# A mixture-of-experts stream of 30 blocks: one loop over both sequences, results scattered by token, and another order of rounds

## What was changed

Both sequences go through one loop of 30 blocks. All blocks are scattered by token with `put_y`; the plain stores, `get_y` and its semaphores are gone, and sequence 0 is read back by `back`, too, which asks for the last six blocks of its own sequence. Four tiles of sequence 0 are finished inside the stream and four of sequence 1 after it. `PREP` spreads the eight steps of preparing sequence 1 over 12 steps instead of 8, its norm and router scaling move from DVE to POOL, and the sorting starts at step 18 instead of 13. POOL issues the scatter of sequence 1 as one run of 32 between block 4's and block 5's results, where it went out four a block before. In the rounds one group each on PE and ACT changes its order; on DVE the last stages of the second layer move one group later into one, with other stages ahead of them.

```diff
     ((MOE, 7, 3), (FRONT, 0, 0)),
-    ((MOE, 8, 3), (SSD, 2, 1), (FRONT, 1, 0)),
+    ((SSD, 2, 1), (MOE, 8, 3), (FRONT, 1, 0)),
...
     ((MOE, 3, 2), (FRONT, 4, 0)),
-    ((MOE, 4, 2), (TAIL, 0, 3), (FRONT, 5, 0)),
+    ((TAIL, 0, 3), (MOE, 4, 2), (FRONT, 5, 0)),
...
-    ((SSD, 4, 1), (MOE, 10, 3), (FRONT, 3, 0), (MOE, 2, 2)),
-    ((MOE, 11, 3), (SSD, 5, 1), (FRONT, 4, 0), (MOE, 3, 2)),
+    ((FRONT, 3, 0), (SSD, 4, 1)),
+    ((MOE, 10, 3), (SSD, 5, 1), (MOE, 2, 2), (FRONT, 4, 0), (MOE, 3, 2)),
...
-URGENT = ((MOE, 11), (SSD, 0), (SSD, 1), (SSD, 2), (SSD, 3), (SSD, 4), (SSD, 5), (SSD, 6), (TAIL, 1))
+URGENT = ((MOE, 10), (MOE, 2), (SSD, 0), (SSD, 1), (SSD, 2), (SSD, 3), (SSD, 5), (SSD, 6), (TAIL, 1))
...
 QA = 0
-QS = QA + 13
+PREP = tuple(QA + 2 + (3 * i + 1) // 2 for i in range(NCHUNK // 4))
+QS = PREP[-1] + 5
...
-        ORDER = (0, 1, 2, 4, 5, 6, 7, 3)
+        ORDER = tuple(range(NT))
         TURN = {u: r for r, u in enumerate(ORDER)}
-        SUM_AT = {NBK + 7: 0, NBK + 10: 1, NBK + 12: 2}
+        SUM_AT = {NBK + 6: 0, NBK + 8: 1, NBK + 10: 2, NBK + 12: 3}
...
         def kept(n):
 
-            if n < NBK:
-                return s_yst[n % RY], 16 * (n // RY + 1)
-            return s_ysc[n % RY], 16 * CH * len(range(n, NBK - 1, -RY))
+            return s_ysc[n % RY], 16 * CH * (n // RY + 1)
...
-            def store_y(n):
-                sp_.wait_ge(s_ysb, n + 1)
-                sp_.dma_start(ys_d[0].rearrange("(n p c) q -> n p c q", p=P, c=CH)[n, :, :, :], ysb[n % RY]).then_inc(s_yst[n % RY], 16)
             def back(u):
                 b, i = divmod(u, NT // NB)
-                for n in range(NB * NBK - RY, NB * NBK):
+                for n in range((b + 1) * NBK - RY, (b + 1) * NBK):
                     sp_.wait_ge(*kept(n))
-                if u >= 5:
-                    sp_.wait_ge(s_ln["ln4"][0].sem, s_ln["ln4"][0].per * TURN[u - 5] + 2)
+                if u >= 4:
+                    sp_.wait_ge(s_ln["ln4"][0].sem, s_ln["ln4"][0].per * TURN[u - 4] + 2)
+                else:
+                    sp_.wait_ge(s_yg, 2 * NT)
                 sp_.dma_start(yl[u], ys_d[b][0:2 * T, :].rearrange("(s p c) q -> p s c q", s=2, p=P)
-                              [:, :, CH * i:CH * (i + 1), :]).then_inc(s_yl[u - 4], 16)
+                              [:, :, CH * i:CH * (i + 1), :]).then_inc(s_yl[u % 4], 16)
...
-            for b in range(NB):
-                last = NBK * (b + 1)
-                for n in range(NBK * b, last):
-                    if n % NBK == 0:
-                        load_x(n)
-                        load_x(n + 1)
-                    e = load_up(n)
-                    if n + 2 < last:
-                        load_x(n + 2)
-                    if 3 <= n < NBK + 3:
-                        store_y(n - 3)
-                    load_down(n, e)
-                    if n - 4 in SUM_AT and n < last - 1:
-                        store(SUM_AT[n - 4])
-            store(1)
-            store(2)
+            load_x(0)
+            load_x(1)
+            last = NB * NBK
+            for n in range(last):
+                e = load_up(n)
+                if n + 2 < last and (n + 2) // NBK == n // NBK:
+                    load_x(n + 2)
+                load_down(n, e)
+                if n + 2 < last and (n + 2) // NBK != n // NBK:
+                    load_x(n + 2)
+                if n + 1 in SUM_AT:
+                    back(SUM_AT[n + 1])
+                if n - 4 in SUM_AT:
+                    store(SUM_AT[n - 4])
+            store(NT // NB - 1)
             for u in range(NT // NB, NT):
                 back(u)
-            for u in ORDER[3:]:
+            for u in range(NT // NB, NT):
                 store(u)
...
-            def experts(b):
-                first, last = NBK * FT * b, NBK * FT * (b + 1)
-                turn_x(NBK * b)
-                turn_x(NBK * b + 1)
-                up(first)
-                up(first + 1)
-                for q in range(first, last):
+            def experts():
+                last = NB * NBK * FT
+                turn_x(0)
+                turn_x(1)
+                up(0)
+                up(1)
+                for q in range(last):
                     n, f = divmod(q, FT)
                     if q + LAG < last:
                         up(q + LAG)
-                    if f == 1 and n + 2 < NBK * (b + 1):
+                    if f == 1 and n + 2 < NB * NBK:
                         turn_x(n + 2)
                     if q == QA:
                         attention(1, ps[7], 0)
                     if q == QA + 1:
                         attention(1, ps[7], 1)
-                    if QA + 2 <= q < QA + 2 + TC // 2:
-                        half(TC // 2 + q - QA - 2, ps[7], 1)
+                    if q in PREP:
+                        half(TC // 2 + PREP.index(q), ps[7], 1)
                     down(q)
-                    if f == 2 and n > NBK * b:
+                    if f == 2 and n > 0:
                         turn_y(n - 1)
-                    if q == QS + 3:
+                    if q == QS + 5:
                         ranks(1, ps[7])
-                turn_y(NBK * (b + 1) - 1)
+                turn_y(NB * NBK - 1)
 
...
-                elif k == 11:
-                    s_ln["ln2"][0].begin(t, LN_RES)
                     yield from ln_stats(dve, "ln2", t, x2)
...
-                if b == 1:
-                    if n >= NBK + 1:
-                        dve.wait_ge(s_did, n - NBK)
-                    V.tensor_scalar(didf[:], mine, kind, float(T), ALU.not_equal, ALU.mult).then_inc(s_did0, 1)
+                if n >= 1:
+                    dve.wait_ge(s_did, n)
+                V.tensor_scalar(didf[:], mine, kind, float(T), ALU.not_equal, ALU.mult).then_inc(s_did0, 1)
                 dve.wait_ge(s_gdif, 2 * (n + 1))
                 V.tensor_tensor(gsel[n % RD][:], gsel[n % RD][:], gdif[:], ALU.add).then_inc(s_gsel, 1)
-                if b == 1:
-                    if n >= NBK + RD:
-                        dve.wait_ge(*kept(n - RD))
-                    dve.wait_ge(s_did0, n + 1 - NBK)
-                    V.tensor_tensor(did[n % RD][:], didf[:], xg[n % 2][:, :, P + 1], ALU.add).then_inc(s_did, 1)
+                if n >= RD:
+                    dve.wait_ge(*kept(n - RD))
+                dve.wait_ge(s_did0, n + 1)
+                V.tensor_tensor(did[n % RD][:], didf[:], xg[n % 2][:, :, P + 1], ALU.add).then_inc(s_did, 1)
...
-                dve.wait_ge((s_yget if b == 0 else s_yl)[u % 4], 16 * 2 * CH if b == 0 else 16)
+                dve.wait_ge(s_yl[u % 4], 16 * (u // 4 + 1))
...
-                    if QA + 3 <= q < QA + 3 + TC // 2:
-                        weave(stats3(TC // 2 + q - QA - 3))
-                    if QA + 5 <= q < QA + 5 + TC // 2:
-                        weave(logits3(TC // 2 + q - QA - 5))
-                        weave(norm3(TC // 2 + q - QA - 5))
-                    advance(sort, {0: 7, 1: 6, 2: 4, 3: 6, 5: 7, 6: 7, 7: 5, 8: 5}.get(q - QS, 0))
+                    if q - 1 in PREP:
+                        weave(stats3(TC // 2 + PREP.index(q - 1)))
+                    advance(sort, {0: 7, 1: 6, 3: 4, 4: 6, 6: 4, 7: 4, 8: 4, 9: 4, 10: 4, 11: 4}.get(q - QS, 0))
...
+                if b == 1:
+                    pool.wait_ge(s_ln3r, 4 * (g + 1))
+                    L.tensor_tensor(lg[:, 2 * i:2 * i + 2, :], xp[:, g % 4, :, P:P + NE],
+                                    rstd3[:, at].unsqueeze(2).to_broadcast([P, 2, NE]), ALU.mult).then_inc(s_lg, 1)
+                    for k in range(2):
+                        c = slice(2 * g + k, 2 * g + k + 1)
+                        ins = L.tensor_scalar(x3[b][:, 2 * i + k, 0:P], xp[:, g % 4, k, 0:P], rstd3[:, c], shift3[:, c],
+                                              ALU.mult, ALU.add)
+                    ins.then_inc(s_ln3n, 1)
...
-                pool.wait_ge(s_did, n + 1 - NBK)
+                pool.wait_ge(s_did, n + 1)
                 for c in range(CH):
                     L.indirect_dma_start(ys_d[b][:, :], bass.IndirectOffsetOnAxis(ap=did[n % RD][:, c:c + 1], axis=0),
                                          ysb[n % RY][:, c, :], None).then_inc(s_ysc[n % RY], 16)
 
-            def get_y(lo, hi):
-
-                if lo == 0:
-                    for n in range(NBK - RY, NBK):
-                        pool.wait_ge(*kept(n))
-                    pool.wait_ge(s_pev, TC)
-                for i in range(lo, hi):
-                    u, at = divmod(i, 2 * CH)
-                    k, c = divmod(at, CH)
-                    at = CH * u + c
-                    L.indirect_dma_start(yl[u][:, k, c, :], None, ys_d[0],
-                                         bass.IndirectOffsetOnAxis(ap=pos[0][:, k, at:at + 1], axis=0)
-                                         ).then_inc(s_yget[u], 16)
-
             def experts():
-                for n in range(NB * NBK):
+                for n in range(5):
                     for g in range(TC // 2):
```

(62 more changed lines are left out.)

## What the kernel has to compute

```python
x = _layernorm(x + _L0_attn_ref(x, ...), axis=-1)   # Mamba2 block
x = _layernorm(x + _L0_ffn_ref(x, ...), axis=-1)    # small expert layer
x = _layernorm(x + _L1_attn_ref(x, L1_attn_W_q), axis=-1)   # linear attention
x = _layernorm(x + _L1_ffn_ref(x, ...), axis=-1)
# _L1_ffn_ref:
router_probs = jax.nn.softmax(x_flat @ router_w.T, axis=-1)
expert_weights, expert_indices = jax.lax.top_k(router_probs, K)          # K = 2
expert_weights = expert_weights / (jnp.sum(expert_weights, axis=-1, keepdims=True) + 1e-09)
for e in range(E):
    w_e = jnp.sum(jnp.where(expert_indices == e, expert_weights, 0.0), axis=-1)
    h = jax.nn.relu(x_flat @ w1[e].T + b1[e])
    y = h @ w2[e].T + b2[e]
    out = out + w_e[:, None] * y
```

## Baseline

| | us |
|---|---|
| median of 3 runs | 665.43 |
| lowest, highest | 661.15, 667.54 |
| profiled execution | 662.99 |
| its span in the trace | 661.3 |
| busy in the span: PE | 503.0 |
| busy: DVE | 420.8 |
| busy: ACT | 371.3 |
| busy: POOL | 323.9 |

### One profiled run, no edit

The page is one execution under the profiler, slowest core; times in us unless marked ns, Lnnn a source line. Parts: engine busy times, 40 slices in busy tenths (PEclk is TensorE's granted clock), DMA queues, the critical chain, the costliest instruction groups (busy, mean ns, idle before and its releaser), DMA issues.

```text
span 661.3 us, 8906 instructions
## 1 busy us (share of the span) xinstructions
PE 503.0 (76%) x2551; PEld 398.4 (60%) x2551; DVE 420.8 (64%) x1202; ACT 371.3 (56%) x736; POOL 323.9 (49%) x410
## 2 busy tenths in 40 slices
PE   3665889898989898784765896899968996886500
PEld 1644667686868687563644674688747885664300
DVE  3929789887887886677221388766654664564333
ACT  3255565848484845550311475598965984765404
POOL 0233743536353535553873061377000677777774
PEclk9677799989898987796756798999998997897855
DMA  7033506151415050400112555499736785664252
GB/s 241 24 121 99 202 15 210 28 192 46 155 33 185 18 201 9 145 1 16 46 47 87 177 160 161 145 290 304 237 128 223 245 252 164 183 203 138 72 171 80
DMA packets 31904, 90.16 MB, mean 136 GB/s; under 512 B 6752, under 2 KB 7232, under 8 KB 30480
## 3 DMA queue, kind: packets, MB, share of 16 engines
q1 hardware_dynamic: 26864, 79.23, 36.9%
q0 software_dynamic: 4992, 10.36, 4.7%
HBM read 65.82 MB, written 30.82 MB: 146 GB/s over the span
## 4 chain that ended last, share of the span: by engine, by line
PE 41%; POOL 21%; DVE 14%; issue 14%; ACT 7%; DMA 2%; SPq 0%; DVEq 0%; POOLq 0%; ACTq 0%
POOL y_back L1842 9%; PE ps L933 5%; PE ps L415 4%; PE ps L417 3%; PE ps L416 3%; DVE acc L1381 3%; PE ps L839 3%; ACT x L598 2%; POOL xs L1855 2%; PE ps L871 2%; PE ps L1058 2%; POOL rstdln L590 2%; PE ps L860 2%; PE ps L1055 2%; PE ps L857 2%
## 5 line engine op out<-in xcount | busy, mean ns | idle before, releaser
L1833 POOL DMA_INDIRECT x_sorted<-x,pos x64 | 62.9, 983 | 51.8 <-DVE le L70 24.6
L1842 POOL DMA_INDIRECT y_back<-z,did x44 | 43.9, 999 | 64.5 <-DVE z L1601 51.8
L1640 DVE TENSOR_TENSOR x_lo<-acc,x_hi 128x512 fp32r<-128x512 f32 x60 | 41.2, 686 | 41.9 <-ACT x_hi L1287 41.9
L598 ACT ACTIVATE x<-x,shiftln,rstdln 128x128 f32<-128x128 f32 x80 | 32.8, 483 | 56.6 <-POOL shiftln L592 56.6
L1381 DVE SCALAR_TENSOR_TENSOR acc<-raw,convw_sb,acc 128x512 f32<-128x512 f32 x72 | 57.5, 801 | 6.5 <-ACT raw L1151 5.2
L415 PE MATMUL ps<-wst,stage 128*128 128x512 f32 x120 | 52.2, 435 | 0.0
L417 PE MATMUL ps<-wst,stage 128*128 128x512 f32 x120 | 49.5, 412 | 0.0
L416 PE MATMUL ps<-wst,stage 128*128 128x512 f32 x120 | 49.3, 411 | 0.0
L933 PE MATMUL ps<-Wu_sb,h 128*128 128x128 f32 x256 | 42.8, 318 | 4.9 <-DVE h L1495 4.9
L933 PEld LDWEIGHTS ps<-Wu_sb,h 128*128 128x128 f32 x256 | 37.4, 222 | 9.6 <-DVE h L1495 6.4
L1287 ACT ACTIVATE x_hi<-ps,bsel 128x512 fp32r<-128x512 f32 x60 | 42.4, 707 | 0.0
(11 more groups left out here) (279 smaller groups left out, 1535.4 us busy)
## 6 DMA issues: line engine op xcount, KB each, us to landing
stage<-w_split SPq DMA_DIRECT2D x60, 512.0 KB, 4.9
w_split<-wst SPq DMA_DIRECT2D x8, 1024.0 KB, 10.2
xg<-x_sorted SPq DMA_DIRECT2D x30, 264.0 KB, 3.3
x_sorted<-in_pad SPq DMA_DIRECT2D x6, 1056.0 KB, 8.7
rows<-decay_rows SPq DMA_DIRECT2D x8, 512.0 KB, 4.9
y_back<-z SPq DMA_DIRECT2D x9, 256.0 KB, 3.2
wraw<-in_w1T SPq DMA_DIRECT2D x8, 256.0 KB, 9.0
wraw<-in_w2T SPq DMA_DIRECT2D x8, 256.0 KB, 9.5
```

The source lines that it names most:

```text
L598: ins = nc.scalar.activation(x[:, c, :], x[:, c, :], ACT.Identity, scale=stats[k][t % len(stats[k])][2][:, c:c + 1], bias=shift[k][t % len ...
L1640: V.tensor_tensor(h1_lo[i], h1[i], h1_hi[i].bitcast(F32), ALU.subtract).then_inc(s_hlo, 1)
L1833: L.indirect_dma_start(xs_d[b][:, :], bass.IndirectOffsetOnAxis(ap=pos[b][:, k, c:c + 1], axis=0), x3[b][:, c, :], None).then_inc(s_scat, 16)
L1842: L.indirect_dma_start(ys_d[b][:, :], bass.IndirectOffsetOnAxis(ap=did[n % RD][:, c:c + 1], axis=0), ysb[n % RY][:, c, :], None).then_inc( ...
```

## Forecast, written ahead of the run

The prediction took POOL's scatters and gathers to set the pace of the second sequence's blocks. From 665 us it took 48, added 23 for stall and delayed sorting (640), then took 3 more: 637 us, 8 times in 10 between 616 and 660.

## On the chip

New time over old: 1.0093, so slower.

The changed kernel takes 669.48 us (median of 20 runs, 664.86 to 672.92) against 664.88 us (20 runs, 657.90 to 672.17) for the kernel before. The ratio is 1.0093, with a 95% interval of 1.0071 to 1.0114; it leaves out slow executions, and so puts the loss at about 6 us where the medians differ by 4.6 us. The two profiled executions lie 9.9 us apart, so single stages of them can be off by some microseconds.

The account below looks back on a forecast made before the run.

Parts of the forecast that it names:

- GpSimd's gathers set the pace of the second half, 18 us go with them: Second sequence's blocks: POOL's scatters and gathers set the pace; removing the gathers saves 2.3 us in about eight blocks, 18 us.
- One run of 32 scatters stalls the stream by 18 us: First half: results wait behind the 40 us run; six result buffers cover about five blocks, then DVE stalls an estimated 18 us.
- The norms on GpSimd delay the preparation by 5 us: Preparation of sequence 1: norms moved to POOL between its scatters delay the sorting by an estimated 5 us.
- a run 20 us later: First half, adverse case only: the single run of 32 scatters starts 20 us later, because sorting waits for POOL.
- the strongest way to the other side: Scatter run 20 us later, stall doubled to 36 us, rounds losing 1 us each: about 680 us; chance of slower 0.09.
- The reordered rounds count as zero: Rounds with changed order of groups: counted as zero, within 8 us either way.
- One loop saves 16 us where the two met: Between sequence 0's last result and sequence 1's first: 22.6 us where one block takes 6.6; one loop without drain saves 16 us.
- The last gathers leave the end: 14 us, and 3 for one tile less: Kernel's end: the last eight gathers (10 us) and about 4 us of late scatters go; one tile fewer finished saves 3 us.

## Looking back

### Why the prediction was wrong

The forecast was 637 us, 28 us faster; the kernel became 6 us slower. The main cause is that three things in the same diff as the single loop cost 20.6 us together: with them put back the kernel took 646.7 us, 2.2% less than the kernel before (ratio 0.9783 against 1.0093). In two of them other engines wait for GpSimd's queue. ScalarE's norm (the scaling and shifting of a finished tile of the first sequence) had been moved from after the third step of a block to after the first (a line that the diff above does not print); put back alone it gave 1.5% (9.8 us). The preparation of the second sequence, put back on its old timetable and partly on VectorE, gave another 1.5%. The old order of the rounds gave 0.5%. The forecast had nothing for the norm's place and for the rounds, and 5 us for the preparation. What is left of the miss, about 10 us, are gains that were put too high, above all at the end. Step by step:

- **GpSimd's gathers set the pace of the second half, 18 us go with them.** This step failed. The last nine blocks took 79.3 us before and 71.3 us after: 8 us. With ScalarE's norm back in its old place they took 60.5 us, 18.8 us less than before, so the size of the gain itself was right. What failed is the tacit step that nothing else would hold these blocks. GpSimd works out a tile's scale only after a block's four scatters (5 us). ScalarE came to the norm before that and stood for up to 3.7 us, 6.2 us in four norms; with it every eviction of that block was late, and TensorE waited 10.7 us for them, against 3.4 us with the norm put back. The blocks with a norm took 9 to 13 us instead of 6.5. The wait is not all of it: one of these blocks took 9.9 us with a wait of 0.2 us, since the norm itself (1.65 us) also stands ahead of what TensorE needs next. The Trainium skill, page "PSUM — Partial Sum Buffer", section "Engine vs sequencer instructions", says that the queues of ScalarE, VectorE and GpSimd are strict first-in-first-out; the trace agrees, the next eviction starting at 578.06 us, right behind the norm that waited until 576.51.
- **One run of 32 scatters stalls the stream by 18 us.** The size came out (24.4 us between two results instead of 6.5), in part by luck: six result buffers were named, but the eight lists of destinations ran out first (VectorE stood 17.7 us writing one), and the run was late. And the stall is not a cost of its own. With both rings made larger it vanished and the kernel gained only 3.0 us, since the run still ended 40 us after a late start, and the next sequence's rows, the read-back and the norms wait for the same queue.
- **The norms on GpSimd delay the preparation by 5 us.** This step failed by what it left out. The results were delayed by less (block 9's was 11.3 us late where block 0's had been 8.2), but the run of scatters started 24 us later than before (447.2 against 423.5 us), 16 us of them beyond the late start of the stream. The new timetable also starts the sorting at step 18 instead of 13, and the sorting was the last thing that the run waited for; the forecast had a run 20 us later only in what it named as the strongest way to the other side. With the preparation put back the run started as soon behind block 0's result as before, within 2 us, and the stall fell to 13.1 us.
- **The reordered rounds count as zero.** They cost 3 to 4 us: 3.2 us came back with the old order in the changed kernel, and the new order alone made the kernel before 3.8 us slower. That lies within the 8 us that the forecast allowed.
- **One loop saves 16 us where the two met.** It saved 11.9: from block 13's to block 16's result took 31.3 us before and 19.4 after. The gap was compared with one block's time, but block 14's result had come only 2.1 us after block 13's, because nothing was left to interleave with it.
- **The last gathers leave the end: 14 us, and 3 for one tile less.** From the last result to the end it took 38.7 us before and 35.0 after, so this term was mis-sized by 13 us. The tile was sized right: finishing took 24.6 us for five tiles before and 21.2 us for four after. The gathers were not on the path. VectorE began to finish tiles 14.2 us after the last result before and 13.8 us after: in both kernels it first waited for a read-back that can start only when the last scatter has landed, and while GpSimd issued the last eight gathers (631.5 to 641.5 us) VectorE was already finishing tiles that had been read back, from 636.7 us on. The late scatters did not leave either: the last one went out 7.7 us after the last result before, and 7.1 us after.

The timeline of VectorE in the kernel before, and then in the kernel after, from the last result on:

```profile
622.55 0.69 DVE L1601 TENSOR_TENSOR z<-ps,gsel 128x512 f32<-128x512 f32 x1 [1.43 <-PE ps L1024]
636.72 0.69 DVE L1623 TENSOR_TENSOR x<-h,x 128x512 f32<-128x512 f32 x1 [13.48 <-DMA h<-y_back]
```

```profile
636.22 0.69 DVE L1586 TENSOR_TENSOR z<-ps,gsel 128x512 f32<-128x512 f32 x1 [2.02 <-PE ps L1016]
650.01 0.69 DVE L1597 TENSOR_TENSOR xdt<-xs,x 128x512 f32<-128x512 f32 x1 [13.11 <-DMA xs<-y_back]
```

Both wait 13 us for a read-back; only the kernel before still had gathers under way meanwhile, so they lay beside this wait and the finishing, not on top of it. The chain of waits of the kernel after has the last parts of its 13 us, behind the 7.1 us of scatters (start, length, what):

```profile
643.30 2.25 DMA y_back<-z,did
...
645.69 4.30 DMA xs<-y_back
```

Behind the last four scatters come 2.25 us of landing and 4.30 us of reading. The Trainium skill, page "DMA: Bandwidth & Descriptors", section "Anatomy of one DMA — SWDGE (gpsimd) path", gives a fixed cost of about 2 us a transfer, most of it the receipt of the last write. The 2.25 us of this row fit the figure; what they are made of no run here shows.

The loss that the forecast named as the strongest way to the other side, a run of scatters 20 us later with a doubled stall, was half of what happened: the run was 24 us later, but the stall stayed at 18 us, and the norm's new place was not in it.

### What to carry to other kernels

When work moves to an engine that takes its work in order, follow what other engines wait for from that engine, not only whether its total fits: GpSimd's 374 us of 671 did fit, and yet two places where others meet its queue, a norm and a preparation, gave 9.8 us each when they were put back. A stall at a full ring can be the symptom of a queue that is behind: here a larger ring only moved it (3 us gained of 18), and an earlier start shortened it (17.7 to 13.1 us) without removing it. And in a diff with several edits the smallest one, a step number in one condition, can be worth as much as the others; it deserves its own line in the sum.

### What was not expected of the hardware

VectorE's convolution instructions, 72 of the same shape, took 57.5 us in the kernel before, and 58.0 us in both changed kernels with the old rounds; with the new rounds they took 64.9 to 65.2 us in five traces. Two timelines of the kernel after show one such instruction, DVE first and POOL second:

```profile
181.59 0.74 DVE L1370 SCALAR_TENSOR_TENSOR acc<-raw,convw_sb,acc 128x512 f32<-128x512 f32 x1
182.51 1.50 DVE L1370 SCALAR_TENSOR_TENSOR acc<-raw,convw_sb,acc 128x512 f32<-128x512 f32 x1
```

```profile
181.89 1.57 POOL L1773 TENSOR_TENSOR x1T_lo<-x1T,x1T_hi 128x512 fp32r<-128x512 f32 x1 [4.69 <-ACT x1T_hi L1200]
```

The instruction that starts while GpSimd works on a 128x512 tile takes 1.50 us instead of 0.74. (The one ahead of it overlaps GpSimd's, too, but started first, and keeps its 0.74 us.) The Trainium skill, page "GPSIMD Engine Reference", section "8. Key points", says that GpSimd shares its SBUF interfaces with VectorE and contends with VectorE instructions that read two SBUF inputs; this one reads two, and the row fits. With the new order of the rounds these two lie side by side more often (in 17 to 20 rows of VectorE's timelines against 5 to 8 with the old one), which may be a part of its 3 to 4 us; that was not tested by itself.
